# An AdaLN block on eight cores: the attention stacks of two head groups copied from SBUF to SBUF

## The chip, the cores and the metric

The kernel runs on the 8 cores of one Trainium2 chip, all with the same program. Two cores share one batch entry, each with half of its query rows. The time is that of the slowest core on the device, in microseconds (us). The runs shown took 298.61 us in the median of 3 (298.59 to 298.86). Profiles come from the hardware profiler; the one shown below is of the core with the longest span, where no other core is named.

## The reference

```
mod = (silu(c) @ wmod) -> six rows per batch entry: sa, ca, ga, sb, cb, gb     # ga, gb kept at least 0.25 from zero
h = layernorm(x) * (1 + ca) + sa
qkv = h @ W_qkv.T + b_qkv        # B=4, S=512, D=512; 16 heads of 32 features
q, k = rope(q), rope(k)
p = softmax(mask_causal(q @ k.T / sqrt(32)))
x = x + ga * ((p @ v) @ W_out.T + b_out)
h = layernorm(x) * (1 + cb) + sb
x = x + gb * sum over 8 experts of weight_e * ((silu(h @ Wg_e) * (h @ Wu_e)) @ Wd_e)   # low-rank terms in experts 0 and 1
```

## The kernel before

Products that need more precision than one pass gives are made of three: each operand is split into a high part (rounded to fp32r) and a low part (the rest), and high x high, high x low and low x high are summed in PSUM. Weights come in pieces of 512 KB through a ring of six raw buffers; ScalarE makes the high part of a piece (L444), GpSimd or VectorE the low part (L347, L637).

The 16 heads go in four groups of four. For group g TensorE makes one tile of keys (128 x 512) and queries (128 x 256) (`qk_tile`). ScalarE adds the bias (`add_bias`, L457 and L458). VectorE rotates (`rotate`: a shuffle, a product with the sines, a sum; L681 to L688) while GpSimd multiplies by the cosines (`times_cos`, L365). ScalarE writes the high part into `qkh[:, 0]` (`qk_high`, L464), GpSimd the low part into `qkh[:, 1]` (`qk_low`, L371). `qkh` is one buffer for all groups, so the parts of the next group wait until these have been read.

The scores of a head want the three products in one matmul: the stack of a group (`stk`) holds 96 rows per head, three blocks of 32. For the keys these are high, low, high, and for the queries high, high, low. Heads lie on partitions in `qkh` (32 each) and behind each other in the stack, so a DMA has to move them. SyncE does that for all four groups in two steps: `stack_out` writes the high and the low part to DRAM (384 KB each, L287), `stack_in` reads five pieces of 128 to 384 KB back (L300), each after the part has landed in DRAM. The scores of the group wait for all five (`scores`, line L1077 for the product, L1079 for the mask).

Each engine works in the order written in the program. The orders that matter here, around the first group:

- TensorE: projection and value tile 0, 1, projection 2 (first needs the bias of group 1 read from PSUM), two modulation columns, scores of group 0 (first three units), value tile 2, the other three units, two modulation columns, projection 3, the transpose of the maxima (`max_transpose`, L1085), value tile 3, gate rows (`mod_row`, L1025, two pairs; the second needs ScalarE's copy of value tile 3, L469), then the transposed scores and the exponentials.
- ScalarE: bias 0, two modulation products (L490), value copy 0, high part 0, bias 1, two modulation products, value copy 1, high part 1, bias 2, two modulation products, value copy 2, high part 2, ..., bias 3, the rows of the maxima (`max_rows`, L480), value copy 3, gate copies.
- VectorE: rotation 0, modulation sums (L717), rotation 1, sums, maxima of group 0 (first three units; L698, L700), rotation 2, sums, the other maxima, their split into two parts (L706, L708), sums, rotation 3, maxima of group 1.
- SyncE: pieces 0 to 14 of the weights, the stack of group 0, pieces 15 to 17, the stack of group 1, the parts of group 2 out, two pieces, group 2 in, group 3 out, and so on.

Of the kernel before, what the change touches and what calls it, by code (L numbers as in the profile page):

```python
# [16 lines left out]
f32 = mybir.dt.float32  # L17
# [8 lines left out]
NB, S, D = 4, 512, 512  # L26
# [4 lines left out]
H, DK = 16, 32  # L31
HG = P // DK
NG = H // HG
KQ = S + Q
# [74 lines left out]
def adaln_program(nc, dram, out):  # L109
    with ExitStack() as ctx:  # L110
# [34 lines left out]
        qkh = sb("qkh", [P, 2, KQ], f32r)  # L145
# [4 lines left out]
        stk_of = lambda g: late_stk if g == 2 else stk[:, g % 3 % 2]  # L150
# [41 lines left out]
        qk_out = [sem(f"qk_out{h}") for h in range(2)]  # L192
        stk_in = [sem(f"stk_in{g}") for g in range(NG)]
# [8 lines left out]
        proj_ready, qk_read, rot_done, sin_done, cos_done, rope_done, qk_hi_done, qk_lo_done = (  # L202
            sem(n) for n in ("proj_ready", "qk_read", "rot_done", "sin_done", "cos_done", "rope_done", "qk_hi_done", "qk_lo_done"))
# [17 lines left out]
        def wait_low(eng, k):  # L221

            eng.wait_ge(lo_dve if ON_DVE[k] else lo_pool, sum(ON_DVE[i] == ON_DVE[k] for i in range(k + 1)))

        def wait_raw(eng, piece):
            i = PLACE[piece]
            eng.wait_ge(raw_in[i % NRAW], 16 * (i // NRAW + 1))

        def wait_stage(eng, stage):

            kind = stage[0]
            if kind == "qk":
                eng.wait_ge(proj_ready, stage[1] + 1)
            elif kind == "v":
                eng.wait_ge(v_ready, NT)
            elif kind == "o":
                eng.wait_ge(out_ready, NQ)
            elif kind == "ag":
                eng.wait_ge(lora_ready, LORA[stage] + 1)
            elif kind == "gu":  # L240
                eng.wait_ge(u_ready, 2 * stage[1] + stage[2] + 1)
            else:
                eng.wait_ge(d_ready, NQ * (stage[1] + 1))
# [25 lines left out]
        with nc.Block() as block:  # L269
            @block.sync  # L270
            def _(sp):
                def piece_in(i):

                    if i >= NRAW:
                        before = SEQ[i - NRAW]
                        if before[0] == "mod":
                            sp.wait_ge(mod_summed, 2 * (MODS.index(before) + 1))
                        else:
                            wait_low(sp, INDEX[before])
                    piece = SEQ[i]  # L280
                    n = PIECE if piece[0] == "mod" else width(INDEX[piece])
                    sp.dma_start(raw[:, i % NRAW, 0:n], dram["pieces"][i, :, 0:n]).then_inc(raw_in[i % NRAW], 16)

                def stack_out(g, part):

                    sp.wait_ge(qk_lo_done if part else qk_hi_done, g + 1)
                    sp.dma_start(dram["qk"][g, part], qkh[:, part, :].bitcast(f32)).then_inc(qk_out[part], 16)  # L287

                def stack_in(g, part):

                    sp.wait_ge(qk_out[part], 16 * (g + 1))
                    if g == 2 and not part:
                        wait_stage(sp, ("qk", 3))
                        wait_stage(sp, ("v",))
                    if g == 3 and not part:
                        sp.wait_ge(st_ready, 6)
                    heads = dram["qk"][g, part].rearrange("(j d) n -> d j n", j=HG)
                    for r, cols in (((1, slice(0, S)), (2, slice(S, KQ))) if part else
                                    ((0, slice(0, KQ)), (1, slice(S, KQ)), (2, slice(0, S)))):
                        sp.dma_start(stk_of(g)[r * DK:(r + 1) * DK, :, cols].bitcast(f32), heads[:, :, cols]).then_inc(stk_in[g], 16)  # L300

                def stack(g):
                    for part in range(2):
                        stack_out(g, part)
                    for part in range(2):
                        stack_in(g, part)

                def pieces_in(lo_, hi_):
                    for i in range(lo_, hi_):
                        piece_in(i)  # L310

                sp.dma_start(tab[:, :], dram["tab"]).then_inc(tab_in, 16)
                for t in range(NT):
                    sp.dma_start(x[:, t, :], dram["x"][:, t, :]).then_inc(x_in[t], 16)
                pieces_in(0, 8)
                sp.dma_start(trig[:, :, :], dram["trig"]).then_inc(trig_in, 16)
                pieces_in(8, 14)
                sp.dma_start(masks[:, :], dram["masks"]).then_inc(mask_in, 16)
                pieces_in(14, 15)
                stack(0)  # L320
                pieces_in(15, 18)
                stack(1)
                for part in range(2):
                    stack_out(2, part)
                pieces_in(18, 20)
                for part in range(2):
                    stack_in(2, part)
                for part in range(2):
                    stack_out(3, part)
                pieces_in(20, 22)  # L330

                sp.wait_ge(cos_done, NG)
                sp.wait_ge(sin_done, NG)
                sp.dma_start(own, dram["own"]).then_inc(own_in, 16)
                sp.dma_start(bout, dram["bout"].rearrange("o d -> (o d)").partition_broadcast(P)).then_inc(bout_in, 16)
                for part in range(2):
                    stack_in(3, part)
                pieces_in(22, len(SEQ))
                for t in range(NQ):
                    sp.wait_ge(y_done, t + 1)  # L340
                    sp.dma_start(out[:, t, :], own[:, t, :]).then_inc(y_out, 16)
                sp.wait_ge(y_out, 16 * NQ)

            @block.gpsimd
            def _(pool):
# [21 lines left out]
                def qk_low(g):  # L367
                    pool.wait_ge(qk_hi_done, g + 1)
                    if g:
                        pool.wait_ge(qk_out[1], 16 * g)  # L370
                    nc.gpsimd.tensor_tensor(qkh[:, 1, :], rrot, qkh[:, 0, :].bitcast(f32), ALU.subtract).then_inc(qk_lo_done, 1)  # L371

                def gate_projection(n):
# [23 lines left out]
                nc.gpsimd.memset(v[:, :, :].rearrange("p t (a b n) -> p (t a) b n", b=3, n=DK)[:, :, 1, :], 1.0).then_inc(v_ones_done, 1)  # L397
                times_cos(0)
                qk_low(0)
                fold(4)  # L400
                fold(5)
                times_cos(1)
                qk_low(1)
                fold(6)
                fold(7)
# [6 lines left out]
                times_cos(3)  # L412
                qk_low(3)
                wait_stage(pool, ("qk", 3))
                wait_stage(pool, ("v",))

# [19 lines left out]
            def _(act):  # L436
# [23 lines left out]
                def qk_high(g):  # L460
                    act.wait_ge(rope_done, g + 1)
                    if g:
                        act.wait_ge(qk_out[0], 16 * g)
                    nc.scalar.activation(qkh[:, 0, :], rrot, ACT.Copy).then_inc(qk_hi_done, 1)  # L464

                def values(t):
                    act.wait_ge(v_ready, t + 1)
                    act.wait_ge(lnt_ready, NC)
                    nc.scalar.activation(v[:, t, :].rearrange("p (a b n) -> p a b n", b=3, n=DK)[:, :, 0:3:2, :],  # L469
                                         ps[:, BT + t % 2, :].rearrange("p (a b n) -> p a b n", b=2, n=DK), ACT.Copy).then_inc(v_done, 1)  # L470
# [530 lines left out]
            def _(pe):  # L1001
# [64 lines left out]
                def scores(g, n):  # L1066

                    pair, u = n // 3, n % 3
                    if n == 0:
                        pe.wait_ge(stk_in[g], 16 * 5)  # L1070
                    if n >= 3:
                        pe.wait_ge(s_read, 6 * g + n - 2)
                    elif u == 2 and g:
                        pe.wait_ge(mneg_done, NM * g)
                    for j, t, c0 in ([(2 * pair + u, 1, 0)] if u < 2 else [(2 * pair, 0, 0), (2 * pair + 1, 0, 2 * P)]):
                        keys = 2 * P * (t + 1)
                        mm(ps[:, BS + u, c0:c0 + keys], stk_of(g)[0:KHL, j, S + t * P:S + (t + 1) * P], stk_of(g)[0:KHL, j, 0:keys],  # L1077
                           start=True, stop=False)
                        last = mm(ps[:, BS + u, c0 + keys - 2 * P:c0 + keys], identb, mask_s, start=False, stop=True)  # L1079
                    last.then_inc(s_ready, 1)  # L1080
# [166 lines left out]
                for n in range(3, 6):  # L1247
                    scores(0, n)
# [125 lines left out]
```

## Time and profile before

| | |
|---|---|
| Median of the runs shown | 298.61 us (298.59 to 298.86) |
| The profiled execution | 299.42 us on the device, span 297.9 us on its slowest core (core 7) |
| Spans of the cores | 291.2 to 297.9 us |
| Busy shares of core 7 | TensorE 84%, VectorE 60%, GpSimd 53%, ScalarE 47% |
| Chain that ended last | TensorE 69%, VectorE 11%, issue 6%, DMA 6%, ScalarE 4%, GpSimd 2% |
| DMA | 49.86 MB, all on SyncE's queue but for the instructions |

Times in rows are us from the start of the core's span. A line such as L1085 is a line of the kernel printed above. "ps<-stk" reads: written, then read. In a timeline the brackets at the end of a row hold the idle time of that engine just before it and what ended it. The granted clock is that of TensorE, as a share of 2.4 GHz.

### The profile page before, as it was taken

What the parts mean: (1) busy time and instruction counts of PE and PEld (TensorE: products, weight loads), DVE (VectorE), ACT (ScalarE), POOL (GpSimd) and SP (SyncE); (2) the same over time, 40 slices, a digit from 0 to 9 for tenths busy, and PEclk for the clock granted to TensorE, in tenths of its full rate; (3) what the DMA queues carried; (4) which work ended last, traced back from release to release, by engine and by line L of the source; (5) the groups of instructions that cost most, each with busy time, mean ns of one, the idle gap of its engine ahead of it and who ended that gap; (6) DMA issues with size and microseconds to landing.
All of it is one profiled execution on the core that took longest, in us unless ns stands there. A gap on an engine that the chain in (4) does not pass through costs nothing.

```text
span 297.9 us, 4990 instructions; the slowest of 8 cores (291.2 to 297.9 us)
## 1 busy us (share of the span) xinstructions
PE 248.7 (84%) x1596; PEld 212.8 (71%) x1596; DVE 180.0 (60%) x283; ACT 140.8 (47%) x226; POOL 157.8 (53%) x79
## 2 busy tenths in 40 slices
PE   0185995798882999327999999999999999999994
PEld 0173884586661777117888878979898999989983
DVE  1456796596689785564834677543655546382255
ACT  2454673148663684743463812735628072634100
POOL 5087445353467333690372730993959669493400
PEclk9999999599998799967999999999999999999999
DMA  6999659699899231362236352277673746440001
GB/s 140 333 279 300 188 213 215 256 227 247 212 234 298 75 90 53 113 226 87 77 136 212 124 160 72 85 212 268 174 273 130 260 155 212 143 143 0 2 0 70
DMA packets 16297, 49.86 MB, mean 167 GB/s; under 512 B 1808, under 2 KB 3088, under 8 KB 16272
## 3 DMA queue, kind: packets, MB, share of 16 engines
q1 hardware_dynamic: 16272, 49.55, 54.4%
q8 instruction: 13, 0.21, 0.3%
q14 instruction: 12, 0.10, 0.1%
HBM read 45.88 MB, written 3.67 MB: 166 GB/s over the span
## 4 chain that ended last, share of the span: by engine, by line
PE 69%; DVE 11%; issue 6%; DMA 6%; ACT 4%; POOL 2%; SPq 1%; DVEq 0%; ACTq 0%; POOLq 0%
PE ps L1007 19%; PE ps L1008 17%; PE ps L1009 17%; DMA stk<-qk_scratch 3%; DMA xv<-in_x 2%; PE ps L1077 2%; PE ps L1194 2%; PE ps L1017 1%; DVE ht L754 1%; PE ps L1079 1%; DMA qk_scratch<-qkh 1%; PE ps L1103 1%; PE ps L1132 1%; PE ps L1165 1%; POOL probs L352 1%
## 5 line engine op out<-in xcount | busy, mean ns | idle before, releaser
L347 POOL TENSOR_TENSOR w_lo<-raw,w_hi 128x1024 fp32r<-128x1024 f32 (+1 forms) x43 | 114.1, 2679 | 77.2 <-ACT w_hi L444 77.2
L1007 PE MATMUL ps<-hx,w_hi 128*128 128x256 f32 (+1 forms) x288 | 85.6, 297 | 3.7 <-DVE hx L674 3.7
L1008 PE MATMUL ps<-hx,w_hi 128*128 128x256 f32 (+1 forms) x288 | 83.3, 289 | 0.0
L1009 PE MATMUL ps<-hx,w_lo 128*128 128x256 f32 (+1 forms) x288 | 83.3, 289 | 0.0
L444 ACT ACTIVATE w_hi<-raw 128x1024 fp32r<-128x1024 f32 (+1 forms) x62 | 60.3, 1032 | 0.7 <-DMA raw<-in_pieces 0.7
L1007 PEld LDWEIGHTS ps<-hx,w_hi 128*128 128x128 f32 x288 | 54.7, 190 | 8.2 <-issue 5.6
L1008 PEld LDWEIGHTS ps<-hx,w_hi 128*128 128x128 f32 x288 | 54.9, 191 | 0.9
L1009 PEld LDWEIGHTS ps<-hx,w_lo 128*128 128x128 f32 x288 | 54.8, 190 | 0.9
L637 DVE TENSOR_TENSOR w_lo<-raw,w_hi 128x1024 fp32r<-128x1024 f32 x19 | 34.3, 1814 | 19.3 <-ACT w_hi L444 18.9
L535 ACT ACTIVATE stk<-probs 128x512 fp32r<-128x512 f32 x16 | 10.1, 633 | 40.1 <-DVE probs L791 40.1
L1009 PE MATMUL ps<-w_hi,stk 128*128 128x512 f32 x72 | 28.5, 395 | 0.0
L791 DVE TENSOR_TENSOR probs<-rope,ps 128x512 f32<-128x512 f32 x16 | 11.0, 685 | 27.8 <-PE ps L1009 23.7
L1007 PE MATMUL ps<-w_hi,stk 128*128 128x512 f32 x64 | 25.3, 396 | 0.0
L1008 PE MATMUL ps<-w_lo,stk 128*128 128x512 f32 x64 | 25.3, 395 | 0.0
L528 ACT ACTIVATE rope<-ps 128x512 f32<-128x512 f32 x16 | 9.4, 590 | 31.4 <-PE ps L1009 23.7
L796 DVE TENSOR_TENSOR stk<-probs,stk 128x512 fp32r<-128x512 f32 x16 | 14.4, 901 | 13.9 <-ACT stk L535 13.9
L352 POOL TENSOR_TENSOR probs<-probs 128x256 f32<-128x256 f32 x12 | 11.0, 930 | 20.3 <-DVE probs L717 20.3
L499 ACT ACTIVATE probs<-ps 128x512 f32<-128x512 f32 x24 | 14.1, 598 | 8.3 <-PE ps L1105 4.8
L1009 PEld LDWEIGHTS ps<-w_hi,stk 128*128 128x128 f32 x72 | 13.5, 188 | 3.3
L1031 PE MATMUL ps<-tab,xv 128*128 128x128 f32 x16 | 3.6, 419 | 14.1 <-DVE xv L653 14.1
L698 DVE TENSOR_REDUCE mx<-ps 128x1 f32<-128x512 f32 x16 | 10.6, 680 | 7.4 <-PE ps L1079 7.3
L371 POOL TENSOR_TENSOR qkh<-rope,qkh 128x768 fp32r<-128x768 f32 x4 | 7.9, 1969 | 12.3 <-ACT qkh L464 9.2
(180 smaller groups left out, 426.8 us busy)
## 6 DMA issues: line engine op xcount, KB each, us to landing
raw<-in_pieces SPq DMA_DIRECT2D x72, 512.0 KB, 4.3
qk_scratch<-qkh SPq DMA_DIRECT2D x8, 384.0 KB, 4.4
stk<-qk_scratch SPq DMA_DIRECT2D x6, 256.0 KB, 6.0
stk<-qk_scratch SPq DMA_DIRECT2D x3, 384.0 KB, 4.7
xv<-in_x SPq DMA_DIRECT2D x4, 256.0 KB, 6.1
trig<-in_trig SPq DMA_DIRECT2D x1, 768.0 KB, 8.2
stk<-qk_scratch SPq DMA_DIRECT2D x6, 128.0 KB, 7.2
hx<-qk_scratch SPq DMA_DIRECT2D x2, 256.0 KB, 6.3
```

What stands on the lines that cost most here:

```text
L347: nc.gpsimd.tensor_tensor(*split_low(pool, k)).then_inc(lo_pool, 1)
L352: nc.gpsimd.tensor_tensor(mod_sum[:, m % 4, 0, :], mod_sum[:, m % 4, 0, :], mod_sum[:, m % 4, 1, :], ALU.add)\
L444: nc.scalar.activation(w_hi[:, k % NSLOT, 0:width(k)], raw[:, PLACE[WEIGHTS[k]] % NRAW, 0:width(k)], ACT.Copy).then_inc(hi_done, 1)
L499: nc.scalar.activation(probs[:, (u // 3) % 2, u % 3, :], ps[:, BT + u % 2, :], ACT.Exp, scale=SCALE)\
L535: nc.scalar.activation(mid_hi[:, e % 2, 2 * c:2 * c + 2, :].rearrange("p f q -> p (f q)"), mid[:, n % 2, :], ACT.Copy).then_inc(mid_hi_don ...
L637: V.tensor_tensor(*split_low(dve, k)).then_inc(lo_dve, 1)
L698: last = V.tensor_reduce(mx[:, 1, j:j + 1], ps[:, BS + u, :], AX.X, ALU.max, negate=True)
L791: V.tensor_tensor(mid[:, n % 2, :], sg[:, n % 2, :], ps[:, BU + n % 2, :], ALU.mult).then_inc(mid_done, 1)
L796: V.tensor_tensor(mid_lo[:, e % 2, 2 * c:2 * c + 2, :].rearrange("p f q -> p (f q)"), mid[:, n % 2, :], mid_hi[:, e % 2, 2 * c:2 * c + 2, ...
L1007: mm(out_ap, l_hi, r_hi, start=start and n == 0, stop=False)
L1008: mm(out_ap, l_hi, r_lo, start=False, stop=False)
L1009: last = mm(out_ap, l_lo, r_hi, start=False, stop=stop and n == len(parts) - 1)
```

## The change

For groups 0 and 1 the DRAM buffer is no longer used. Each block of each head is copied by a DMA of its own straight from `qkh` to the stack, 20 copies a group of 32, 64 or 96 KB. ScalarE issues eight of them (the high part to block 0, 96 KB a head, and to block 2, 64 KB a head) right after it has written the high part; SyncE issues the other twelve (the high part of the queries to block 1, then, after the low part, the low part of the keys to block 1 and of the queries to block 2). The parts of the next group, and the scores, wait until all 20 have landed. Groups 2 and 3 go through DRAM as before.

```diff
+        DIRECT = 2
+        def stack_heads(eng, g, part, row, cols):
+            for j in range(HG):
+                eng.dma_start(stk_of(g)[row * DK:(row + 1) * DK, j, cols].bitcast(f32),
+                              qkh[j * DK:(j + 1) * DK, part, cols].bitcast(f32)).then_inc(stk_in[g], 16)
+        def qkh_read(eng, g, part):
+            if g < DIRECT:
+                eng.wait_ge(stk_in[g], 16 * 5 * HG)
+            else:
+                eng.wait_ge(qk_out[part], 16 * (g - DIRECT + 1))
...
+                def stack_directly(g):
+                    sp.wait_ge(qk_hi_done, g + 1)
+                    stack_heads(sp, g, 0, 1, slice(S, KQ))
+                    sp.wait_ge(qk_lo_done, g + 1)
+                    stack_heads(sp, g, 1, 1, slice(0, S))
+                    stack_heads(sp, g, 1, 2, slice(S, KQ))
...
-                    sp.wait_ge(qk_out[part], 16 * (g + 1))
+                    sp.wait_ge(qk_out[part], 16 * (g - DIRECT + 1))
...
-                stack(0)
+                stack_directly(0)
                 pieces_in(15, 18)
-                stack(1)
+                stack_directly(1)
...
                 def qk_low(g):
                     pool.wait_ge(qk_hi_done, g + 1)
                     if g:
-                        pool.wait_ge(qk_out[1], 16 * g)
+                        qkh_read(pool, g - 1, 1)
...
                 def qk_high(g):
                     act.wait_ge(rope_done, g + 1)
                     if g:
-                        act.wait_ge(qk_out[0], 16 * g)
+                        qkh_read(act, g - 1, 0)
                     nc.scalar.activation(qkh[:, 0, :], rrot, ACT.Copy).then_inc(qk_hi_done, 1)
+                    if g < DIRECT:
+                        act.wait_ge(qk_hi_done, g + 1)
+                        stack_heads(act, g, 0, 0, slice(0, KQ))
+                        stack_heads(act, g, 0, 2, slice(0, S))
...
                     if n == 0:
-                        pe.wait_ge(stk_in[g], 16 * 5)
+                        pe.wait_ge(stk_in[g], 16 * (5 * HG if g < DIRECT else 5))
```

## Rows read from the trace of the kernel before

**Rows 1.** Spans of the cores: length, mean granted clock.

```profile
core 1: 297.6 us, clock 0.964
...
core 7: 297.9 us, clock 0.960
```

**Rows 2.** Chain of waits, core 1, 39 to 56 us: start, length, what.

```profile
41.39 2.16 POOL qkh L371
...
43.61 2.72 DMA qk_scratch<-qkh
...
46.74 7.26 DMA stk<-qk_scratch
```

**Rows 3.** Stretches of core 0: length, busy time of each engine, granted clock, DMA.

```profile
46.90:48.90 2.00, 0.04 (x1) 0.02 (x1) 1.42 (x4) 2.00 (x4) 0.96 (x1) 1.00 1.03 258
50.40:53.80 3.40, 3.40 (x10) 2.61 (x9) 3.29 (x5) 0.91 (x2) 2.77 (x3) 0.51 0.99 382
53.80:57.00 3.20, 3.20 (x22) 2.57 (x21) 3.03 (x6) 2.00 (x4) 0.84 (x1) 0.99 0.50 130
```

**Rows 4.** Line 300 on core 7: issues of SyncE (ns), landing (us).

```profile
L300 SPq DMA_DIRECT2D stk<-qk_scratch x15: 303/429/1099, 43.2 to 84.4; - x15
...
DMA to landing us min/median/max: 4.6/6.1/9.6
```

**Rows 5.** DMA issues of the page: count, size, time to landing.

```profile
out<-trig SPq DMA_DIRECT2D x2, 256.0 KB, 2.1
```

**Rows 6.** Timeline of ScalarE, core 1.

```profile
40.40 0.85 ACT L464 ACTIVATE qkh<-rope 128x768 fp32r<-128x768 f32 x1 [0.47 <-DVE rope L688]
42.36 0.69 ACT L457 ACTIVATE rope<-ps,tab 128x512 f32<-128x512 f32 x1 [1.11 <-PE ps L1009]
42.95 0.47 ACT L458 ACTIVATE rope<-ps,tab 128x256 f32<-128x256 f32 x1
...
49.90 0.85 ACT L464 ACTIVATE qkh<-rope 128x768 fp32r<-128x768 f32 x1 [4.20 <-DVE rope L688]
50.65 0.67 ACT L457 ACTIVATE rope<-ps,tab 128x512 f32<-128x512 f32 x1
```

**Rows 7.** Timeline of VectorE, core 1.

```profile
36.43 1.06 DVE L681 STREAM_SHUFFLE rope<-rope 128x768 f32<-128x768 f32 x1
...
39.35 0.96 DVE L688 TENSOR_TENSOR rope<-rope 128x768 f32<-128x768 f32 x1 [0.17 <-DVE rope L685]
...
45.04 1.03 DVE L681 STREAM_SHUFFLE rope<-rope 128x768 f32<-128x768 f32 x1
...
49.67 1.66 DVE L717 SCALAR_TENSOR_TENSOR probs<-raw,scT,probs 128x256 f32<-128x256 f32 x4
...
59.59 0.96 DVE L688 TENSOR_TENSOR rope<-rope 128x768 f32<-128x768 f32 x1 [0.17 <-DVE rope L685]
...
65.43 0.17 DVE L708 TENSOR_TENSOR mx_rows<-mx,mx_rows 128x8 fp32r<-128x8 f32 x1
```

**Rows 8.** Timeline of TensorE, core 1.

```profile
44.78 0.40 PE L1007 MATMUL ps<-hx,w_hi 128*128 128x512 f32 x1
...
54.14 0.64 PE L1077 MATMUL ps<-stk 96*128 96x512 f32 x1 [4.19 <-DMA stk<-qk_scratch]
...
59.78 0.39 PE L1077 MATMUL ps<-stk 96*128 96x512 f32 x1
...
66.07 0.27 PE L1085 MATMUL ps<-tab,mx_rows 128*112 128x128 f32 x1
...
68.97 1.02 PE L1025 MATMUL ps<-probs,ones 128*128 128x256 f32 x4
70.42 1.10 PE L1025 MATMUL ps<-probs,ones 128*128 128x256 f32 x4 [0.42 <-ACT xv L469]
```

**Rows 9.** Timeline of TensorE, core 7.

```profile
53.69 0.77 PE L1077 MATMUL ps<-stk 96*128 96x512 f32 x1 [4.98 <-DMA stk<-qk_scratch]
...
71.28 1.10 PE L1025 MATMUL ps<-probs,ones 128*128 128x256 f32 x4 [0.43 <-ACT xv L469]
```

More of the change, by code:

```diff
@@ L300, in stack_in @@
                         sp.dma_start(stk_of(g)[r * DK:(r + 1) * DK, :, cols].bitcast(f32), heads[:, :, cols]).then_inc(stk_in[g], 16)
[L302 to L306, printed above, removed]
                 def pieces_in(lo_, hi_):
```

## The prediction

> **What bounds the kernel now.** I read the spans first, then the chain of waits between 39 and 56 us, then each engine's timeline in that stretch on the core that will be last there. In the spans [rows 1] cores 7 and 1 end last, 0.3 us apart, so a gain counts only as far as both get it. The chain of waits of core 1 [rows 2] shows why the stretch matters: GpSimd makes the low part of group 0 (2.16 us), a DMA carries it to DRAM (2.72 us), another brings it back into the stack (7.26 us), and only then does TensorE start the first scores. The TensorE timeline has the idle time ahead of that start: 4.19 us on core 1 [rows 8], 4.98 on core 7 [rows 9]. Behind such a wait the clock falls. On core 0 [rows 3] TensorE was nearly idle for 2.0 us and then, a little later, ran 3.4 us at a granted clock of 0.51, the 1.2 GHz level, with 10 matmuls where the next 3.2 us at 0.99 held 22. Each of the eight cores has such a stretch behind this wait.
>
> Core 1 is the one to calculate with. Its wait is the shorter one, but it reaches the scores at 49.95 us (54.14 - 4.19), core 7 at 48.71 (53.69 - 4.98): once the wait is gone, core 1 is 1.24 us behind. I follow one point there, the second pair of gate rows at 70.42 us [rows 8]. From it core 1 takes 227.2 us to the end; from the same point at 71.28 [rows 9] core 7 takes 226.6. What moves this point moves the core's end.
>
> **What is removed.** Groups 0 and 1 lose the trip through DRAM, 2.72 + 7.26 us behind the low part [rows 2]. The copies that replace it can start when the low part is written, at 43.55 us. SyncE then has eight left to issue. An issue of SyncE takes 0.429 us in the median [rows 4]; 8 x 0.43 = 3.44 us brings the last to 47.0 us. How long a small SBUF-to-SBUF copy takes to land no row shows. The nearest are 2.1 us for the 256 KB output at the end, with nothing beside it [rows 5], and 4.6 us for the quickest stack load, into the same 32 partitions [rows 4]. I take 2.5, nearer to the first because the last copies are 32 KB: landed at 49.5 us, before TensorE wants it. So the 4.19 us go. The other end, 51.6 us, comes back below.
>
> **What is added, and what queues behind it.** ScalarE now issues eight DMAs after each of the two high parts, in its instruction stream, behind a wait for its own write. No row shows an issue by ScalarE. SyncE's run from 0.30 to 1.10 us [rows 4]; I take their median, 0.43, so 3.44 us a group. Behind it in ScalarE's order stands the bias of the next group, and for that wait TensorE (the next projection), VectorE (the rotation) and GpSimd (the cosine product).
>
> Group 0: the high part ends at 41.25 us [rows 6]; 0.1 us for the wait, 3.44 for the issues, 1.06 for the two bias instructions (42.36 to 43.42 before, rows 6) put the bias at 45.85 instead of 43.42 us. TensorE was ready for the third projection at 44.78 us [rows 8] and now starts it at 46.0: 1.2 us lost. VectorE began its rotation at 45.04 [rows 7], now at 45.95. It needs 3.88 us if it goes as the first one did (36.43 to 40.31, rows 7), since it then starts level with the cosine product as that one did: 49.83 us, no later than before. If it keeps the 4.7 us that lie between 45.04 and the high part at 49.90 [rows 6, 7], it is 0.8 late.
>
> Group 1: the high part goes from 49.93 to 50.78 (it has to find all twenty copies of group 0 landed, 49.5); 0.1 + 3.44 + 1.06 us put the end of the next bias at 55.4 instead of 51.7 us [rows 6]. Nothing covers this one. The third rotation starts at 55.5 and ends at 59.36 us; before, it ended at 60.55 [rows 7], since it stood behind maxima that waited for the late scores. From there to the split maxima of group 0 VectorE has 5.05 us of work in order (60.55 to 65.60, rows 7): 64.41 us, 1.2 us earlier than before.
>
> TensorE would be there sooner. From its first scores at 51.15 (49.95 + 1.2) it has 1.2 us of scores, 2.9 us of a value tile and then what took 6.29 us from 59.78 to 66.07 [rows 8]: 61.55 us. So it waits for VectorE ahead of the transpose of the maxima, where it did not wait before, from 61.55 to 64.65 us. **The wait changes place, and VectorE's chain behind ScalarE's issues becomes the bound.** From the transpose to the second pair of gate rows are 2.90 and 1.45 us (66.07 to 68.97 to 70.42, rows 8): 69.0 us, 1.4 us earlier than before.
>
> A new wait of 3.1 us is longer than the one on core 0 that a low clock followed [rows 3]. The value tile behind it takes 2.9 us at the high level and twice that at the low one, so the loss lies between 0 and 2.9 us. I take 1.0, as the low stretch of 3.4 us can cover the tile in part only. That makes 70.0 us, **a gain of 0.4 us on core 1**, whose span ends at 297.2. Core 7, 1.24 us ahead of it, comes to 68.8 against 71.28 before, and so to 295.4. The slowest span goes from 297.9 to 297.2. The profiled execution took 299.42 us on the device, 1.5 us around its span and 0.8 over the median of the runs shown; I put the difference on that median: 298.6 - 0.7 = **297.9 us**.
>
> Edits priced at nothing: SyncE issues 24 copies instead of 14 DMAs for these groups, but it is free for its next weight pieces at about 47 us as before, and they find an emptier queue. The high and low parts of groups 1 and 2 wait for all copies of the group before instead of one landing in DRAM: those of group 1 are issued by 56.5 us, and the next high part is wanted at 59.4. If these copies took over 2.9 us to land, the high part of group 2 would be late by the rest, and ScalarE, due next at the rows of the maxima at 65 us, could take some 2 us of that. Groups 2 and 3 keep their way through DRAM.
>
> **Rivals.** *The clock holds.* The new wait falls so that the value tile runs at 2.4 GHz: core 1 gains 1.4 us and ends at 296.2, time 296.9. Against it stands what followed the shorter wait on core 0 [rows 3].
>
> *The issues cost ScalarE next to nothing.* Then the bias stays at 51.7 us, VectorE is free at 51.33 [rows 7], does three maxima (2.0 us) and the chain of 3.88 + 5.05: 62.25 us; 0.25 + 2.90 + 1.45 + 1.0 gives 67.85, a gain of 2.6 on core 1, time 295.7. SyncE's rows speak against it: none is under 0.30 us. The Trainium skill's page DMA: Bandwidth & Descriptors, section Issuing engines are not separate DMA queues, calls the time to initiate a DMA "usually small relative to the DMA itself"; by that rule this rival would hold.
>
> *The issues are dear, the slower side.* Each 0.1 us per issue is worth 1.6 us, sixteen issues standing in one line, so from about 0.51 us per issue (70.0 + 1.3 us at the point) the kernel is slower than before. For it: ScalarE and SyncE now issue at the same time, and SyncE has rows up to 1.10 us, with transfers outstanding [rows 4]. At that end sixteen times 0.67 us more make 10.7 us: time 308.6. At 0.6 us it is 300.6.
>
> *The copies land late.* At 4.6 us behind the last issue the high part of group 1 starts at 51.6, 1.7 us late, and all behind it: 71.7 us, time 299.6. The Trainium skill, same page, Rules for kernel authors, says that under 64 KB "you're paying mostly overhead", and the copies have 32 to 96 KB; by that rule this rival would hold. Rows 4 and 5 leave both open.
>
> **Chances.** The forecast 0.40, in its own range of 296.9 to 299.0; the clock holds 0.17; issues cheap 0.15; dear 0.18, mostly near the turning point (300 to 301); late 0.10. A measurement here tells 0.2%, 0.6 us, from no change. Faster by more than that: 0.25 from the forecast, 0.16 and 0.14 from the next two, 0.55. Same: 0.12 from the forecast and 0.06 from the edges, 0.18. Slower: 0.27. The range 295.5 to 300.4 takes in the cheap issues at one end and late landings or 0.59 us per issue at the other, and leaves out the rest.
>
> **What the changed profile would show.** Right: no wait of TensorE for the stack at the first scores; a wait of 1.2 us for ScalarE ahead of the third projection; eight issues of 0.43 us on ScalarE after each of two high parts; a wait of about 3 us for VectorE ahead of the transpose of the maxima, with a low clock behind it. Wrong: a wait for the stack that stays; issues of ScalarE far from 0.43 us; no wait at that transpose, in which case the whole wait is won; the second pair of gate rows later than before on core 1.

## The result and the profile after

The changed kernel takes 303.79 us in the median of 4 runs (302.58 to 308.0), the kernel before on the same chip 298.74 (298.59 to 298.99): 1.0155 times as long, with a 95% interval of 1.0117 to 1.0193. In the longest run two cores had a lower clock than the others, and the ratio leaves it out, as the ratios further on leave out such longer runs. The forecast was 297.9. The profiled execution took 302.58 us, 301.0 of them on core 3.

Spans of the cores after, with mean granted clock, against [rows 1]:

```profile
core 1: 298.2 us, clock 0.936
...
core 3: 301.0 us, clock 0.954
...
core 7: 299.6 us, clock 0.953
```

All eight spans now lie between 298.2 and 301.0 us; before, they went from 291.2 to 297.9. Core 0 went from 291.8 to 300.1, core 1 only from 297.6 to 298.2, but core 1's first high part also started 2.6 us earlier this time (at 37.84 us, against the 40.40 of [rows 6]). From the first high part on, something now sets the same pace for every core. The timeline of ScalarE on core 3 shows it, against [rows 6] (start, length, what, idle time before it):

```profile
38.62 0.85 ACT L481 ACTIVATE qkh<-rope 128x768 fp32r<-128x768 f32 x1 [0.44 <-DVE rope L709]
39.55 5.16 ACTq L234 DMA_DIRECT2D stk<-qkh  x8
44.92 0.69 ACT L474 ACTIVATE rope<-ps,tab 128x512 f32<-128x512 f32 x1 [5.45 <-issue]
45.50 0.47 ACT L475 ACTIVATE rope<-ps,tab 128x256 f32<-128x256 f32 x1
...
50.13 0.84 ACT L481 ACTIVATE qkh<-rope 128x768 fp32r<-128x768 f32 x1 [2.09 <-DVE rope L709]
51.06 5.18 ACTq L234 DMA_DIRECT2D stk<-qkh  x8
56.45 0.69 ACT L474 ACTIVATE rope<-ps,tab 128x512 f32<-128x512 f32 x1 [5.47 <-issue]
57.03 0.47 ACT L475 ACTIVATE rope<-ps,tab 128x256 f32<-128x256 f32 x1
```

Eight issues hold ScalarE for 5.2 us, in each of two groups, where 3.44 were counted. The line of the copies, against [rows 4] (issues in ns, then the landing in us, min/median/max):

```profile
L234 SPq DMA_DIRECT2D stk<-qkh x24: 515/575/645, 39.5 to 58.0; - x24
L234 ACTq DMA_DIRECT2D stk<-qkh x16: 522/604/747, 39.5 to 55.6; - x16
...
DMA to landing us min/median/max: 1.9/2.8/5.4
```

An issue takes 604 ns on ScalarE and 575 on SyncE; they follow each other every 0.63 us. None is as short as the 429 ns of [rows 4]. The landings differ by group: over all cores the copies of group 0 land 1.8 to 2.7 us after issue, those of group 1 1.9 to 5.5 us. Ahead of group 1 SyncE has issued three weight pieces of 512 KB, the last of which lands at 52 to 57 us. That these hold up the copies is likely, as group 1's copies land quickest on core 5, where the pieces land first, but no run takes them away.

TensorE on core 3, against [rows 8, 9], only what it waited for:

```profile
46.11 0.47 PE L1028 MATMUL ps<-hx,w_hi 128*128 128x512 f32 x1 [2.94 <-ACT rope L475]
...
66.75 0.43 PE L1106 MATMUL ps<-tab,mx_rows 128*112 128x128 f32 x1 [4.67 <-DVE mx_rows L729]
```

The wait for the stack is gone, as forecast. In its place TensorE waits ahead of the third projection (2.9 to 3.3 us over the cores) and ahead of the transpose of the maxima (2.2 to 4.7). VectorE on core 3, against [rows 7], says why the second one is there:

```profile
57.68 0.01 DVE L702 LOAD_MASK_SELECT rope<-rope  x1 [3.88 <-ACT rope L475]
...
66.32 0.17 DVE L729 TENSOR_TENSOR mx_rows<-mx,mx_rows 128x8 fp32r<-128x8 f32 x1
```

VectorE stands idle for 3.88 us until ScalarE has done bias 2, then works without a pause to the split maxima. The clock behind it, in stretches of core 3 and core 1 (length, busy time of TensorE matmul, weight load, VectorE, ScalarE, GpSimd, granted clock, DMA), against [rows 3]:

```profile
67.00:71.00 4.00, 4.00 (x11) 3.13 (x11) 3.90 (x8) 2.13 (x8) 3.12 (x3) 0.50 0.72 171
```

```profile
67.00:71.00 4.00, 3.97 (x19) 3.00 (x17) 3.90 (x7) 2.98 (x10) 3.29 (x3) 1.00 0.95 247
```

On core 3 value tile 3 runs at 1.2 GHz, 11 matmuls in 4 us; on core 1, behind a wait of only 2.17 us and after a low stretch from 44.9 to 51.7, it runs at 2.4 GHz, 19 matmuls. Seven of the eight cores have a low stretch behind this wait, as core 3 has.

### The profile page after: what moved, and what is told of

The parts are those of the page before. It is cut to its first block, busy times and chain, and to the rows that moved or that the text cites. A ratio compares the mean times of both kernels' runs of the same rounds, so it can differ in the third digit from the quotient of the medians.

```text
span 301.0 us, 5014 instructions; the slowest of 8 cores (298.2 to 301.0 us)
## 1 busy us (share of the span) xinstructions
PE 249.1 (83%) x1596; PEld 213.0 (71%) x1596; DVE 181.5 (60%) x283; ACT 140.3 (47%) x226; POOL 157.5 (52%) x79
## 4 chain that ended last, share of the span: by engine, by line
PE 69%; DVE 14%; issue 7%; ACT 3%; DMA 3%; ACTq 2%; POOL 1%; SPq 1%; DVEq 0%; POOLq 0%
PE ps L1028 19%; PE ps L1029 17%; PE ps L1030 17%; DMA xv<-in_x 3%; PE ps L1215 2%; ACTq L234 2%; PE ps L1038 2%; PE ps L1098 1%; DVE mx_rows L727 1%; DVE mx L719 1%; DVE ht L775 1%; PE ps L1186 1%; DVE rope L706 1%; PE ps L1124 1%; DVE probs L738 1%
## 5 line engine op out<-in xcount | busy, mean ns | idle before, releaser
L556 ACT ACTIVATE stk<-probs 128x512 fp32r<-128x512 f32 x16 | 10.1, 632 | 40.4 <-DVE probs L812 40.4
L1030 PE MATMUL ps<-w_hi,stk 128*128 128x512 f32 x72 | 28.5, 395 | 0.0
L1029 PEld LDWEIGHTS ps<-w_lo,stk 128*128 128x128 f32 x64 | 12.0, 188 | 2.6
```

Of the source, the lines that this page charges most:

```text
L556: nc.scalar.activation(mid_hi[:, e % 2, 2 * c:2 * c + 2, :].rearrange("p f q -> p (f q)"), mid[:, n % 2, :], ACT.Copy).then_inc(mid_hi_don ...
L1029: mm(out_ap, l_hi, r_lo, start=False, stop=False)
L1030: last = mm(out_ap, l_lo, r_hi, start=False, stop=stop and n == len(parts) - 1)
```

## The experiments

Theory A: ScalarE's in-order stand, eight issues at 0.6 us in each group, holds up the bias, with it rotation and maxima, and a low clock follows TensorE's new waits. Rival B: the copies themselves, their number, transfers or landing. Of e3, e8 and e9 only the times count: their large copies put the wrong heads into the stack, so the output is not the reference's.

The cores enter the stage at different times, and not the same ones in each execution: the first high part starts between 36.6 and 40.4 us before, 36.6 and 38.8 after. So I compare two lengths, read on each core from the timelines of ScalarE and TensorE: from the start of the first high part to the transpose of the maxima, and from there to the start of the last product of the gate rows. Least and most over the eight cores; ratios are to the kernel before, with 95% intervals.

| kernel | ScalarE's issues a group | first high part to transpose, us | transpose to gate rows, us | ratio of times |
|---|---|---|---|---|
| before | 0 | 23.4 to 27.7 | 5.1 | 1 |
| after | 8 | 28.0 to 28.5 | 4.8 to 7.2 | 1.0155 (1.0117 to 1.0193) |
| e1, group 0 direct | 8, one group | 25.1 to 26.7 | 4.8 to 6.3 | 1.0038 (1.0013 to 1.0063) |
| e2, group 1 direct | 8, one group | 26.0 to 27.3 | 4.8 to 6.3 | 1.0095 (1.0065 to 1.0125) |
| e3, four copies | 2 | 23.0 to 23.8 | 6.0 to 7.2 | 0.9954 (0.9934 to 0.9975) |
| e5, issues after the bias | 8 | 22.4 to 23.2 | 6.8 to 9.2 | 1.0102 (1.0069 to 1.0136) |
| e6, e1 and e5 together | 8, one group | 23.0 to 23.3 | 4.8 to 6.4 | 0.9982 (0.9956 to 1.0008) |
| e7, after, TensorE kept busy | 8 | 28.0 to 29.5 | 4.7 to 4.8 | 1.0127 (1.0065 to 1.0190) |
| e8, ScalarE two (cores 0 to 3) | 2 | 23.0 to 23.6 | 6.4 to 8.0 | 1.0051 (1.0015 to 1.0087) |
| e9, SyncE two | 8 | 29.7 to 31.2 | 6.0 to 7.2 | 1.0237 (1.0203 to 1.0272) |
| e10, e6, TensorE kept busy | 8, one group | 23.1 to 23.4 | 4.7 to 4.8 | 0.9950 (0.9928 to 0.9973) |
| e11, before, TensorE kept busy | 0 | 23.3 to 26.0 | 4.8 to 5.1 | 1.0005 (0.9987 to 1.0024) |

**One group alone (e1, e2).** Group 0 or group 1 is direct, the other goes through DRAM as before:

```diff
-        DIRECT = 2
+        DIRECT = (0,)        # e1; (1,) in e2
```

> Group 0 is copied directly as in the change, group 1 goes through DRAM as before, so ScalarE has eight issues instead of sixteen. Theory A (the changed kernel is slow because ScalarE stands 5.2 us in its issues after each high part, and the second stand, behind which the bias of group 2 and VectorE's rotation wait, is not covered): the bias of group 2 comes 5 us earlier, the wait ahead of the transpose of the maxima falls from 4.7 us to about 1, and the time is 296.5 to 298.0 us, below the kernel before. Theory B (the copies themselves are slow or disturb the other transfers, and the issues only look busy): half of the loss stays, 300 to 302 us.

> Group 0 goes through DRAM as before, group 1 is copied directly. Theory A: the stand of ScalarE after the second high part falls into the time in which TensorE waits for the stack of group 0 and VectorE for its scores, so it costs at most 1 us: 298.5 to 299.7 us. That would show that the second stand costs only because the wait for the stack is gone. Theory B: half of the loss stays here too, 300 to 302 us.

Measured: 300.01 and 301.61 us. Both medians lie under the change's, though the intervals of e2 and of the change just overlap. Neither reaches theory A's range, and both lie in rival B's of 300 to 302 us. So the times alone speak for B here, and what speaks for A has to come from the rows. TensorE's waits on core 3, first of e1, then of e2:

```profile
45.30 0.76 PE L1038 MATMUL ps<-hx,w_hi 128*128 128x512 f32 x1 [2.94 <-ACT rope L485]
64.15 0.30 PE L1116 MATMUL ps<-tab,mx_rows 128*112 128x128 f32 x1 [0.53 <-DVE mx_rows L739]
```

```profile
52.06 0.47 PE L1108 MATMUL ps<-stk 96*128 96x512 f32 x1 [3.65 <-DMA stk<-qk_scratch]
66.22 0.43 PE L1116 MATMUL ps<-tab,mx_rows 128*112 128x128 f32 x1 [2.08 <-DVE mx_rows L739]
```

Each group's eight issues bring a wait of their own: group 0's the one ahead of the third projection (2.9 to 3.7 us over the cores), group 1's the one ahead of the transpose (none to 3.3). In e1 the first eats what the stack's wait gave back; in e2 the stack's wait is still there and the other comes on top. A part of e2 does belong to rival B: its copies land 4.8 to 9.1 us after issue, and on three cores the gate rows wait 1.0 to 1.5 us for ScalarE, which has waited for that landing, in the way shown under e5.

**Four copies (e3).** The same 1152 KB a group in four copies of 96 partitions, two by each engine:

```diff
-            for j in range(HG):
-                eng.dma_start(stk_of(g)[row * DK:(row + 1) * DK, j, cols].bitcast(f32),
-                              qkh[j * DK:(j + 1) * DK, part, cols].bitcast(f32)).then_inc(stk_in[g], 16)
+            for j in range(row, row + 2):
+                eng.dma_start(stk_of(g)[0:KHL, j, :].bitcast(f32),
+                              qkh[0:KHL, part, :].bitcast(f32)).then_inc(stk_in[g], 16)
```

> The bytes of each group (1.15 MB) go in four copies of 96 partitions and 288 KB instead of twenty of 32 partitions, two issued by ScalarE and two by SyncE; the stacks then hold the features of the wrong heads, so the output is not the reference's. Theory A: ScalarE stands about 1.2 us instead of 5.2, the time is 295 to 296.5 us. Theory B (bytes from SBUF to SBUF): 301 us or more as in the changed kernel. For the cost of one issue: if the SBUF source makes it 0.6 us it stays 0.6 here; if the 32 partitions do, it is 0.43 us.

Measured: 297.6 us, 6.2 under the change with the same bytes, though 1.1 over theory A's range. The wait ahead of the third projection is gone, the one ahead of the transpose is not. Here two rows of ScalarE and one of TensorE, core 1:

```profile
39.82 1.23 ACTq L234 DMA_DIRECT2D stk<-qkh  x2
41.27 0.69 ACT L472 ACTIVATE rope<-ps,tab 128x512 f32<-128x512 f32 x1 [1.52 <-PE ps L1027]
```

```profile
62.66 0.43 PE L1103 MATMUL ps<-tab,mx_rows 128*112 128x128 f32 x1 [3.83 <-DVE mx_rows L726]
```

ScalarE stands 1.23 us and still waits for TensorE afterwards: it holds nobody up. In the first group the two issues take 602 and 597 ns, so it is not the 32 partitions that make it dear. That moving the bytes is cheap this way leaves open whether ScalarE's issues or all the small copies were dear; e8 and e9 part these.

**The same copies out of DRAM (e4).** Both parts go to DRAM as before, and the same twenty copies read them from there:

```diff
-                              qkh[j * DK:(j + 1) * DK, part, cols].bitcast(f32)).then_inc(stk_in[g], 16)
+                              dram["qk"][g, part][j * DK:(j + 1) * DK, cols]).then_inc(stk_in[g], 16)
```

> The same twenty copies in the same order by the same engines, but read from the DRAM buffer, into which SyncE first writes the parts; ScalarE waits for that. A look at the cost of one issue: 0.6 us as in the changed kernel if the form (32 partitions) or two engines issuing at once make it dear, 0.43 us as for SyncE's loads before if the SBUF source does. The time itself says little, 303 to 308 us, as ScalarE also waits some 3 us for the write.

One execution took 310.97 us, 3 more than expected, since the copies now wait for the trip to DRAM. What it is for is the price of an issue, on the same line, form and core as in the changed kernel:

```profile
L234 SPq DMA_DIRECT2D stk<-qk_scratch x24: 302/416/641, 40.5 to 67.2; - x24
L234 ACTq DMA_DIRECT2D stk<-qk_scratch x16: 360/441/599, 40.5 to 61.5; - x16
```

441 ns on ScalarE against 604, 416 on SyncE against 575. So neither ScalarE as an issuer nor two engines at once make an issue dear: what differs is the source, and one in SBUF costs 0.16 us more. Why it does, no run shows.

**Issues after the bias (e5, e6).** ScalarE issues its eight behind the bias of the next group, so that they hold up neither bias nor rotation; both groups direct in e5, group 0 alone in e6:

```diff
                 add_bias(1)
+                stack_high(0)
...
                 add_bias(2)
+                stack_high(1)
```

> Both groups direct as in the changed kernel, but ScalarE issues its eight copies after the bias of the next group instead of ahead of it. Theory A (the loss is ScalarE's in-order stand of 5.2 us a group, which holds up the bias): TensorE starts the third projection without the wait of 2.9 us, the bias of group 2 ends some 4 us earlier than in the changed kernel, the split maxima come at 62 to 63 us instead of 66.3, the wait ahead of the transpose falls to 1 us or less, a wait of 1 to 2 us for the stack comes back (the last copy is issued at about 48.6 us), and the time is 294 to 297 us. Rival B (the copies themselves, their transfers or their place on the queues, cost the time): the same forty copies move, so the time stays at 301 us or more.

> Only group 0 direct, group 1 through DRAM, and ScalarE's eight issues after the bias of group 1. Theory A: the kernel with only group 0 direct (300.0 us) loses the wait of 2.9 to 3.7 us ahead of the third projection and the low clock behind it, and gains a wait of 1 to 2 us for the stack: 295.5 to 297.5 us. Rival B: 300 us as before, since the issues take as long wherever they stand.

Measured: 301.95 and 298.12 us, both above theory A's range, and e5 in rival B's. The first step came as theory A has it: the transpose comes 5 to 6 us earlier than in the changed kernel (22.4 to 23.3 us behind the first high part, there 28.0 to 28.5), in e5 earlier than in any other kernel here. But e5 then takes 6.8 to 9.2 us from the transpose to the gate rows instead of 5.1. ScalarE and TensorE of core 0:

```profile
62.23 0.84 ACT L491 ACTIVATE qkh<-rope 128x768 fp32r<-128x768 f32 x1 [4.24 <-DMA stk<-qkh]
...
67.79 0.60 ACT L502 ACTIVATE xv<-ps 128x512 f32<-128x512 f32 x1
```

```profile
68.53 1.10 PE L1060 MATMUL ps<-probs,ones 128*128 128x256 f32 x4 [1.75 <-ACT xv L502]
```

The high part of group 2 overwrites the one buffer that the copies of group 1 read, and these land at 62.2 us. The copy of value tile 3 stands behind it in ScalarE's order, and the gate rows wait for that. This is rival B as a second bound, which comes up when the first is gone. In e6 it is not there, and the two lengths sum to 27.8 to 29.7 us (before 28.5 to 32.8). What e6 misses of its 295.5 to 297.5 us lies behind: six of its cores still run value tile 3 in part at the low clock (6.1 to 6.4 us instead of 4.8), and from the gate rows to the end its cores take 227.4 to 228.2 us, where before they took 225.6 to 227.3. The wait's length alone does not decide on the clock: all eight cores wait 2.6 us ahead of the transpose, and two of them (3 and 7) keep the high level.

**Which engine's issues (e8, e9).** ScalarE's eight become two large ones and SyncE keeps twelve, or ScalarE keeps eight and SyncE's twelve become two:

```diff
-                        stack_heads(act, g, 0, 0, slice(0, KQ))
-                        stack_heads(act, g, 0, 2, slice(0, S))
+                        stack_whole(act, g, 0, (0, 1))      # e8: two of 288 KB
...
-                    stack_heads(sp, g, 0, 1, slice(S, KQ))
                     sp.wait_ge(qk_lo_done, g + 1)
-                    stack_heads(sp, g, 1, 1, slice(0, S))
-                    stack_heads(sp, g, 1, 2, slice(S, KQ))
+                    stack_whole(sp, g, 1, (2, 3))           # e9: two of 288 KB
```

> Of the twenty copies of a group, ScalarE's eight become two of 288 KB (96 partitions at a time, so to heads 0 and 1 as a whole; the values in the stack are not the reference's), SyncE keeps twelve of 32 and 64 KB (to heads 2 and 3). Bytes of a group as before, 1152 KB. Theory A (ScalarE's in-order stand of eight issues): ScalarE stands 1.2 us a group instead of 5.2, no wait of TensorE ahead of the third projection, SyncE's last copy issued and landed as late as in the changed kernel, and the time 296.5 to 299 us, near the 297.6 of the kernel with four copies. Rival B (the number of small copies on the queues, or SyncE's late last issue): 301 us or more.

> The mirror of it: ScalarE keeps eight issues a group (96, 64 and 32 KB, heads 0 and 1), SyncE's twelve become two of 288 KB (heads 2 and 3; the values are not the reference's), 1152 KB a group. Theory A: nothing is won by SyncE's fewer issues: the waits ahead of the third projection and of the transpose of the maxima stay, 301 to 304.5 us. Rival B: 297 to 299 us.

Measured: ratios of 1.0051 and 1.0237. The 305.56 us of e9 are 1 over theory A's range: on core 3 ScalarE's eight issues take 5.9 and 6.1 us, one of them alone 1.63. TensorE of e9, core 3:

```profile
46.36 0.47 PE L1034 MATMUL ps<-hx,w_hi 128*128 128x512 f32 x1 [3.72 <-ACT rope L479]
...
67.84 0.43 PE L1112 MATMUL ps<-tab,mx_rows 128*112 128x128 f32 x1 [4.32 <-DVE mx_rows L735]
```

With eight issues on ScalarE both waits stay, whatever SyncE does; with two, the transpose comes 23.0 to 23.6 us behind the first high part. That settles it for theory A up to the transpose. e8 nevertheless missed its 296.5 to 299 us (298.66 x 1.0051 = 300.2). The median of all its ten runs (297.8 to 304.6 us) is 301.5, in rival B's range. In the profiled execution core 5 ends last, 5.2 us behind core 3. These rows of TensorE and ScalarE are of core 3:

```profile
69.04 1.10 PE L1053 MATMUL ps<-probs,ones 128*128 128x256 f32 x4 [3.23 <-ACT xv L497]
```

```profile
62.74 0.85 ACT L489 ACTIVATE qkh<-rope 128x768 fp32r<-128x768 f32 x1 [7.02 <-DMA stk<-qkh]
```

As in e5, ScalarE waits for late landings; the copies took 1.9 to 9.2 us here. On cores 4 to 7, which the table leaves out, the stretch from the transpose to the gate rows takes 6.8 to 10.2 us. So behind the transpose rival B's second bound holds in e8.

**TensorE kept busy (e7, e10, e11).** Extra matmuls with an unused result stand where TensorE waits: sixteen ahead of the transpose in the changed kernel, twelve there in e6, twelve ahead of the first scores in the kernel before:

```diff
+                pe.wait_ge(v_done, 3)
+                w = chunked(hi(("v", 0)), 2)
+                for n in range(16):
+                    mm(ps[:, BT, :], h_hi[:, 0, 0:P], w[:, 0, :], start=True, stop=True)
                 max_transpose(0)
```

> The changed kernel with sixteen extra matmuls of 512 columns (into a PSUM bank that is free then, results unused) ahead of the transpose of the maxima, once ScalarE has copied value tile 2, so that TensorE works through the wait of 2.2 to 4.7 us there. Theory A has a part of the loss from the low clock behind that wait (value tile 3 takes 4.6 us on core 0 and 2.8 on core 1): the tile runs at a granted clock near 1.00 on all cores, and the time is 301 to 302.5 us, 1 to 2.5 us under the changed kernel. Rival: the low stretch there comes whatever TensorE does ahead of it, or costs nothing at the end because other engines set the pace; then the time is 303.5 to 304.5 us.

> A version that may beat both: only group 0 direct, its eight issues of ScalarE after the bias of group 1 (298.1 us), and twelve extra matmuls ahead of the transpose of the maxima, about as long as the wait of 2.6 us there, so that value tile 3 runs at the high clock. Theory A with the low clock behind the wait as a part of the loss: second pair of gate rows 1.5 us earlier, time 296 to 297.5 us. Rival: the stretches of low clock further on, between 103 and 138 us, change with it and give the gain back: 298 us or more.

> The kernel before with twelve extra matmuls of 512 columns (into a free PSUM bank, results unused) ahead of the scores of group 0, where TensorE waits 2 to 5 us for the stack. If the low clock behind that wait costs the 1.5 us that its stretch of 3.4 us at 1.2 GHz takes from the products in it, the scores and value tile 2 run at a granted clock near 1.00 and the time is 296.5 to 298 us. Rival: the low stretch comes all the same, or moves further on: 298.3 to 299 us.

Measured: 302.89, 297.13 and 299.07 us. In e7 the stretch that held 11 matmuls at 0.50 on core 3 runs at the high level:

```profile
67.00:70.00 3.00, 3.00 (x14) 2.47 (x15) 2.96 (x8) 2.13 (x8) 1.87 (x3) 1.00 0.85 250
```

From the transpose to the gate rows all eight cores take 4.7 to 4.8 us instead of up to 7.2. So the low clock follows the wait and costs up to 2.4 us in the stage. At the end 0.9 us are left of it, between what theory and rival expected, and as the intervals of the two ratios overlap, this gain of the whole is not shown. e10 beats both kernels: 0.9950 of the time before, 1.5 us less, as theory A expected. Yet in the profiled executions its last core reaches the end of the gate rows at 67.4 us, before at 72.0, while the longest span falls only from 297.9 to 295.0 us: 1.7 of 4.6 us are given back, in the way the rival had it. e11 shows where. It gains nothing, in its own rival's range, though its cores reach that point at 64.5 to 68.6 us. Its cores 5 and 4 reach it 0.3 us apart (67.95 and 68.28) and end 3.5 us apart (297.7 and 294.2). The stretch between, core 5 and then core 4:

```profile
118.50:139.00 20.50, 9.14 (x35) 7.37 (x36) 11.43 (x17) 8.95 (x15) 11.79 (x5) 0.51 0.43 134
```

```profile
118.50:139.00 20.50, 10.49 (x60) 8.94 (x60) 11.96 (x21) 11.32 (x18) 12.59 (x6) 0.75 0.44 129
```

On core 5 nearly the whole stretch runs at 1.2 GHz, on core 4 only half of it, from 124.4 to 134.7 us. This late low stretch lasts 10.3 to 13.7 us on the cores of the kernel before, 13.7 to 20.5 on those of e10, and 20.5 on the last core of e7. Why it begins earlier on some cores was not settled.

## Why the prediction was wrong

**The price of an issue, the step that failed.** 0.43 us was taken from SyncE's issues with DRAM on one side [rows 4]; from SBUF to SBUF it is 0.60, 0.63 apart, so that eight hold ScalarE for 5.2 us instead of 3.44, and 0.2 us more pass before the bias starts. On core 3 the bias of group 1 ends 7.35 us behind the start of the first high part (45.97 - 38.62), that of group 2 18.9 us (57.50 - 38.62); the forecast had 5.45 and 15.0 (45.85 and 55.4 less the 40.40 of [rows 6]). The 1.9 us of the first group and 2.0 more of the second arrive whole at the transpose: 28.1 us behind the high part (66.75 - 38.62) where 24.25 were forecast (64.65 - 40.40).

**The low clock, a term of the sum that was mis-sized.** 1.0 us was taken between bounds of 0 and 2.9. From the transpose to the second pair of gate rows core 3 takes 6.25 us, at 73.00, where 5.35 were forecast (2.90 + 1.45 + 1.0): 0.9 us more. From there to the end it takes 228.0, not 227.2; that is the core's and not the change's, as core 3 took 228.0 in the kernel before as well (68.98 to 297.0). Together 3.9 + 0.9 + 0.8 = 5.6 us, less 1.8 because the first high part started at 38.62 there and at 40.40 on the core of the forecast: 3.8 us, from the 297.2 forecast to the span of 301.0. The other 2.1 us between 297.9 and 303.79 come nearly all from the profiled executions: the one before took 0.8 us more than its median, the one after 1.2 less.

**The core.** Core 1 was chosen since it was last. Its high part had started latest of all, and in the next execution it started at 37.84. Only for that did its second pair of gate rows come at 70.26 us, no later than the 70.42 before. A lateness from ahead of the stage says nothing of the change; on the early cores, with a stack's wait of 2.0 us (core 0), the same stand of ScalarE stood against half the gain.

**What held.** The wait for the stack went, with the copies of group 0 landing 1.8 to 2.7 us after issue (2.5 taken). Those of group 1 took up to 5.5, more than the 2.9 from which on the forecast had the next high part late; that part came late on core 1 alone, by 0.1 us, since its rotation was late too. The wait went where the forecast put it, and VectorE's chain behind ScalarE's issues became the bound, 4.67 us instead of 3.1. The wait ahead of the third projection is 2.9 instead of 1.2.

**The rivals.** The dear issues held, but its sum did not: 300.6 us at 0.6, with 303.79 measured. Its turning point of 0.51 us was wrong by its own terms, too: core 1 reaches the 297.9 of the slowest core before with its gate rows at 70.7 us (297.9 - 227.2), 0.7 above the forecast's 70.0, and over sixteen issues that is 0.47 us. The reason given for it did not hold: SyncE's copies of the low parts, issued when ScalarE had done (57.33 us and later on core 3), are no quicker, and e4 has both engines at 0.42 to 0.44. Cheap issues fell. The sentence of the Trainium skill on it (DMA: Bandwidth & Descriptors, Issuing engines are not separate DMA queues), that initiating is usually small relative to the DMA itself, does not fit copies of 32 to 96 KB here: 0.60 us beside a landing of 2.8 in the median of core 3, eight times in one engine's order. The late landing did not decide the changed kernel, but it bounds e5 and e8 and is a part of e2. That the clock holds came true on core 1 alone.

## What to carry to other kernels

Count what a compute engine issues as its own work, at the price of an issue with the same source and destination, and look at what stands behind it in the engine's order: here eight issues a group cost more than the trip through DRAM that they replaced, and two large ones, which put the wrong heads into the stack, held up neither bias nor rotation. Follow a stage from its own start on every core, not on the core that happened to be last. When a wait is taken away, look at the next user of the buffer that the copies read: once the first bound was gone, their landing was the next.

## What the runs showed of the hardware

- Issuing a copy with its source in SBUF took 0.575 us (SyncE) and 0.604 (ScalarE) in the median of core 3, the same copy with its source in DRAM 0.416 and 0.441 (e4). Single issues took up to 1.63 us (e9, core 3).
- Copies of 32 to 96 KB landed 1.8 to 2.7 us after issue in group 0 of the changed kernel and 1.9 to 5.5 in group 1, behind three weight pieces of 512 KB; in e5 up to 8.5, in e2 up to 9.1.
- Where TensorE worked through a wait, the low granted clock behind it did not come: on all eight cores in e7 and e10, on seven in e11, where core 7 was left with 1.6 us of the wait and ran at 0.50 from 52.7 to 56.1 us. The one between 118 and 139 us began earlier on some cores (e11: at 118.7 us on core 5, at 124.4 on core 4), and gains made ahead of it did not reach the end whole.
